# Reordered engine lists and 55 products of zeros in an attention and expert layer

## The diff under test

The tables of beats get new numbers for every operation on every engine, so each engine's list has another order; the operations, tiles and semaphores stay. GpSimd sets a tile `blank` to zero, and TensorE multiplies it by itself (128 rows, 512 columns, bf16, into `ps_pv`) 13 times at its start, 18 times before the first step of maxima, and twice in each of the first 12 steps: 55 products in all. Nothing reads their result.

```diff
@@ -38,33 +38,39 @@
 BY_PAIR = dict(
-    load_x=-1520, load_tokens=92, expand=(-190, -179, -167, -156, -145, -134, -122, -111, -100, -89, -77, -66),
-    project=(-548, -514, -499, -410), values=-227,
-    split_x=-1248, high_qk=(-451, -316), copy_v=-79,
-    term=(-529, -497, -401, -364),
-    low_x=-675, rotate=(-478, -348), low_qk=(-391, -286), add_bo=502)
+    load_x=-1250, load_tokens=18, expand=(-506, -497, -282, -238, -167, -121, -116, -103, -87, -38, -35, -31),
+    project=(-528, -471, -462, -415), values=-180,
+    split_x=-1082, high_qk=(-408, -356), copy_v=-55,
+    term=(-469, -430, -411, -383),
+    low_x=-787, rotate=(-561, -434), low_qk=(-399, -382), add_bo=575)
 BY_BATCH = dict(
-    set_max=338, load_w=370,
-    attend=(1, 36, 130, 174, 209, 248), turn_max=310, times_v=(676, 690, 726, 769), turn_o=814, turn_attn=857,
-    project_o=938, turn_x1=1098, route=1136,
-    exponent=(441, 482, 522, 560, 598, 636), copy_max=330, copy_o=795, copy_attn=868, norm1=1037, copy_x1=1118,
-    high_w=230,
-    take_max=(22, 34, 60, 120, 155, 168, 194, 213, 234, 261, 274, 288), normalise=826, residual1=950, shift1=1015,
-    copy_logits=1150, low_w=250,
-    cut=(463, 535, 548, 590, 621, 659), root1=1000)
+    set_max=261, load_w=357,
+    attend=(42, 87, 157, 191, 228, 247), turn_max=334, times_v=(699, 724, 739, 779), turn_o=820, turn_attn=873,
+    project_o=958, turn_x1=1105, route=1148,
+    exponent=(450, 469, 524, 611, 682, 711), copy_max=419, copy_o=773, copy_attn=957, norm1=1044, copy_x1=1135,
+    high_w=435,
+    take_max=(77, 96, 121, 180, 185, 264, 267, 299, 302, 312, 322, 330), normalise=895, residual1=998, shift1=1067,
+    copy_logits=1192, low_w=586,
+    cut=(424, 431, 503, 507, 516, 540), root1=893)
 FIRST_BY_ACT = (1, 3, 5, 7, 9, 11)
+WARM_FIRST = 13
+WARM_MAXIMA = 18
+WARM_STEPS = (2,) * 12
 W_PARTS = 4
@@ -74,28 +80,30 @@
 CHUNKS = ((0, 8), (8, 16))
-BY_CHUNK = dict(save_scores=380, turn_scores=340, routing_exp=14, copy_scores=360,
-                routing=tuple(4 + 16 * k for k in range(18)))
-BEGIN = 16 * FRAME + 480
+BY_CHUNK = dict(
+    save_scores=868, turn_scores=570, routing_exp=103, copy_scores=617, routing=(42, 101, 106, 107, 108, 143, 149,
+    159, 163, 192, 222, 226, 226, 246, 302, 358, 361, 415))
+BEGIN = 16 * FRAME + 657
 PAIR_FRAME = 512
 UNIT = 32
 HIDS = 4
 PARTS = 4
 EXPERT_LAYER = dict(
-    load_scores=tuple(UNIT * (4 * k + 8) - PAIR_FRAME for k in range(PARTS)), store=896,
-    hidden=tuple(UNIT * i for i in range(UNITS)), add_unit=tuple(UNIT * (i + 3) for i in range(UNITS)), turn_y=704,
-    split_x1=288 - PAIR_FRAME, relu=tuple(UNIT * i for i in range(UNITS)),
-    hidden_high=tuple(UNIT * (i + 1) for i in range(UNITS)), norm2=832,
-    low_x1=320 - PAIR_FRAME, hidden_low=tuple(UNIT * (i + 2) for i in range(UNITS)),
-    scale_y=tuple(UNIT * (2 * e + 5) for e in range(EXPERTS)), moments2=768, shift2=820,
-    add_y=tuple(UNIT * (2 * e + 6) for e in range(EXPERTS)), root2=800)
+    load_scores=(-306, -148, -23, 101), store=852,
+    hidden=(0, 0, 12, 70, 99, 138, 169, 177, 201, 279, 297, 309, 357, 365, 427, 434), add_unit=(79, 100, 138, 174,
+    213, 262, 269, 298, 326, 359, 372, 443, 461, 482, 515, 554), turn_y=681,
+    split_x1=-251, relu=(-23, 12, 61, 95, 110, 133, 167, 203, 238, 266, 287, 328, 370, 391, 424, 441),
+    hidden_high=(10, 52, 70, 104, 136, 152, 199, 207, 259, 292, 351, 353, 395, 433, 463, 472), norm2=818,
+    low_x1=-214, hidden_low=(21, 60, 94, 141, 193, 202, 247, 267, 269, 322, 368, 401, 435, 454, 487, 524),
+    scale_y=(127, 205, 290, 302, 407, 465, 539, 601), moments2=771, shift2=797,
+    add_y=(151, 298, 302, 329, 424, 479, 495, 621), root2=780)
 def beats(steps, stride, count, begin=0):
@@ -188,6 +196,7 @@
         ident_bf = sb("ident_bf", [P, P], BF16)
         neg_half = sb("neg_half", [P, 4])
         exp_spare = sb("exp_spare", [P, 1])
+        blank = sb("blank", [P, P], BF16)
         rank = sb("rank", [P, EXPERTS])
@@ -291,6 +300,7 @@
         w_split = sem("w_split")
         wqkv_ready = sem("wqkv_ready")
         neg_half_set = sem("neg_half_set")
+        blank_set = sem("blank_set")
         spread_cleared = [sem("spread_cleared0"), sem("spread_cleared1")]
         v_zeroed = sem("v_zeroed")
         v_cleared = sem("v_cleared")
@@ -495,6 +505,12 @@
                 pe.matmul(dst, w_low, rows_high, start=False, stop=False)
                 return pe.matmul(dst, w_high, rows_low, start=False, stop=stop)
+            def warm(count):
+                for _ in range(count):
+                    pe.matmul(ps_pv[:, 0, :], blank[:], blank[:].unsqueeze(1).to_broadcast([P, 4, P]),
+                              start=True, stop=True)
             def project(p, k):
                 i = p % 2
                 bank, full = fill("project", p, k)
@@ -528,8 +544,12 @@
                         pe.wait_ge(setup_act, 1)
                         pe.wait_ge(setup_dve, 1)
                         pe.matmul(ps_pv[:, 0, 0:D], bv_all, wo_sb[:], start=True, stop=True).then_inc(bo_full, 1)
+                        pe.wait_ge(bo_ready, 1)
+                        warm(WARM_MAXIMA)
                     if m in (0, 2) and n % 2 == 0:
                         pe.wait_ge(spread_set[n // 2 % 2][m // 2], 6 * 16 * (n // 4 + 1))
+                    if s < len(WARM_STEPS):
+                        warm(WARM_STEPS[s])
                     for half in range(2):
                         bank, before = max_bank(s, half)
                         if before:
@@ -694,6 +714,9 @@
                 for t in range(2 * TILES):
                     last = turn(ps_pv[:, 0, t * P:(t + 1) * P], z2T[:, p % 2, t * P:(t + 1) * P])
                 last.then_inc(emit_full, 1)
+            pe.wait_ge(blank_set, 1)
+            warm(WARM_FIRST)
             def at_beat(beat):
                 for n, m in due("attend", beat):
@@ -1220,6 +1243,7 @@
                 heads = v_aug[:, i, :, 0:HEADS * SLOT].rearrange("p t (h s) -> p t h s", s=SLOT)
                 pool.memset(heads[:, :, :, 16 + HD], 1.0).then_inc(v_cleared, 1)
+            pool.memset(blank[:], 0.0).then_inc(blank_set, 1)
             pool.memset(neg_half[:], -0.5).then_inc(neg_half_set, 1)
             pool.iota(rank[:], pattern=[[-1, EXPERTS]], base=EXPERTS, channel_multiplier=0,
                       allow_small_or_imprecise_dtypes=True)
```

## The computation

```python
def _L0_attn_ref(x, wq, bq, wk, bk, wv, bv, wo, bo):
    ...
    q = _apply_rope(q, cos, sin)
    k = _apply_rope(k, cos, sin)
    ...
    scores = jnp.einsum('bhqd,bhkd->bhqk', q, k) / jnp.sqrt(jnp.float32(HEAD_DIM))
    scores = scores + causal
    attn = jax.nn.softmax(scores, axis=-1)
    out = jnp.einsum('bhqk,bhkd->bhqd', attn, v)
    out = out.transpose(0, 2, 1, 3).reshape(B, S, D_MODEL)
    return out @ wo + bo

def _L0_ffn_ref(input, Wg, W1, b1, W2, b2):
    ...
    top_vals, top_idx = jax.lax.top_k(probs, TOP_K)
    ...
    h = jax.nn.relu(jnp.einsum('ebsd,edh->ebsh', xm, W1) + b1[:, None, None, :])
    y = jnp.einsum('ebsh,ehd->ebsd', h, W2) + b2[:, None, None, :]
    return jnp.sum(y * jnp.moveaxis(scores, -1, 0)[..., None], axis=0)

x = _layernorm(x + _L0_attn_ref(x, ...), axis=-1)
x = _layernorm(x + _L0_ffn_ref(x, ...), axis=-1)
```

## Baseline

| | before |
|---|---|
| median of three | 516.38 us (515.79 to 517.38) |
| profiled execution | 517.81 us, span 516.1 us |
| granted TensorE clock over the span | 0.912 |
| TensorE busy | 447.1 us (87%) |
| VectorE busy | 381.7 us (74%) |
| ScalarE busy | 323.3 us (63%) |
| GpSimd busy | 261.9 us (51%) |

### Its profile

The page is one execution under the profiler, slowest core; times in us unless marked ns, Lnnn a source line. Parts: engine busy times, 40 slices in busy tenths (PEclk is TensorE's granted clock), DMA queues, the critical chain, the costliest instruction groups (busy, mean ns, idle before and its releaser), DMA issues.

```text
span 516.1 us, 9691 instructions
## 1 busy us (share of the span) xinstructions
PE 447.1 (87%) x3524; PEld 304.4 (59%) x3524; DVE 381.7 (74%) x717; ACT 323.3 (63%) x537; POOL 261.9 (51%) x240
## 2 busy tenths in 40 slices
PE   4388988999999998899887898889898989898982
PEld 3245555565556565556554576657676767676761
DVE  5375668858886787885772279988888888888883
ACT  3103447656666663564666587678888888888881
POOL 5233456745656563573453334355555555555653
PEclk9675779989998997897998799999999999999996
DMA  4516122154240404105003402334324233333300
GB/s 129 120 42 199 51 58 70 43 125 124 51 118 10 117 23 97 31 26 125 25 3 88 80 27 64 72 82 108 101 83 100 83 103 83 103 81 102 83 21 20
DMA packets 30207, 39.64 MB, mean 77 GB/s; under 512 B 3792, under 2 KB 14032, under 8 KB 30160
## 3 DMA queue, kind: packets, MB, share of 16 engines
q1 hardware_dynamic: 29680, 38.24, 29.0%
q10 hardware_dynamic: 480, 0.79, 0.7%
HBM read 23.94 MB, written 2.23 MB: 51 GB/s over the span
## 4 chain that ended last, share of the span: by engine, by line
PE 45%; DVE 21%; ACT 12%; issue 10%; POOL 8%; DMA 2%; SPq 0%; POOLq 0%; ACTq 0%; DVEq 0%
PE ps_pv L615 8%; PE ps_max L561 7%; DVE row_max L931 6%; POOL probs L1205 5%; DVE spread L1056 5%; PE ps_max L541 4%; ACT probs L778 3%; PE ps_pass L494 3%; PE ps_score L494 3%; PE ps_max L494 2%; ACT spread L849 2%; PE ps_max L496 2%; PE ps_max L495 2%; PE ps_score L495 2%; PE ps_score L496 2%
## 5 line engine op out<-in xcount | busy, mean ns | idle before, releaser
L931 DVE TENSOR_REDUCE row_max<-ps_max 128x2 f32<-128x512 f32 (+1 forms) x192 | 126.3, 685 | 46.0 <-PE ps_max L561 46.0
L778 ACT ACTIVATE probs<-ps_score 128x1024 f32<-128x1024 f32 x96 | 98.2, 1023 | 90.9 <-PE ps_score L581 90.6
L1056 DVE TENSOR_TENSOR spread<-probs,spread 128x512 fp32r<-128x512 f32 x128 | 111.3, 879 | 25.6 <-ACT spread L849 25.2
L1205 POOL TENSOR_TENSOR probs<-probs 128x512 f32<-128x512 f32 x56 | 87.0, 1554 | 80.3 <-DVE probs L1068 80.2
L1187 POOL TENSOR_SCALAR_AFFINE_SELECT probs<-probs 128x512 f32<-128x512 f32 (+1 forms) x96 | 77.2, 808 | 93.2 <-ACT probs L778 92.9
L842 ACT ACTIVATE probs<-ps_max,b_sb 128x512 f32<-128x512 f32 x128 | 88.1, 688 | 36.0 <-PE ps_max L496 34.5
L849 ACT ACTIVATE spread<-probs 128x512 fp32r<-128x512 f32 x128 | 79.7, 624 | 0.0
L494 PE MATMUL ps_score<-spread,w_high 128*128 128x512 f32 x128 | 54.4, 425 | 17.6 <-DVE spread L1056 16.6
L541 PE MATMUL ps_max<-mask_bf,ident_bf 128*128 128x256 bf16 (+1 forms) x192 | 53.1, 333 | 16.7 <-DVE row_max L931 9.9
L615 PE MATMUL ps_pv<-probs,v_aug 128*32 128x256 f32 (+1 forms) x1024 | 59.5, 370 | 4.3 <-POOL probs L1187 4.3
L561 PE MATMUL ps_max<-spread 31*128 31x128 f32 (+1 forms) x512 | 57.9, 326 | 3.7 <-ACT probs L778 2.9
(11 more groups left out here) (111 smaller groups left out, 679.2 us busy)
## 6 DMA issues: line engine op xcount, KB each, us to landing
early<-score_rows SPq DMA_DIRECT2D x32, 512.0 KB, 4.9
spread<-parts SPq DMA_DIRECT2D x90, 128.0 KB, 2.7
early<-in_xT SPq DMA_DIRECT2D x8, 256.0 KB, 3.0
x_bo<-in_x SPq DMA_DIRECT2D x8, 256.0 KB, 2.8
out<-probs SPq DMA_DIRECT2D x8, 256.0 KB, 5.1
spread<-neg_max SPq DMA_DIRECT2D x64, 4.0 KB
x1T<-in_w SPq DMA_DIRECT2D x1, 1024.0 KB, 5.7
spread<-parts ACTq DMA_DIRECT2D x6, 128.0 KB, 4.2
```

The lines of the kernel that those rows point to most:

```text
L778: act.activation(probs[:, n % 2, m * 2 * BANK:(m + 1) * 2 * BANK], ps_score[:].rearrange("p a b -> p (a b)"), ACT.Exp, scale=SCALE).then_i ...
L931: dve.tensor_reduce(out=dst, in_=ps_max[:, bank, :].rearrange("p (g q) -> p g q", q=q), axis=AXIS.X, op=ALU.max).then_inc(max_read[bank], 1)
L1056: dve.tensor_tensor(hid_low[:, u % HIDS, :], hid[:, u % HIDS, :], hid_high[:, u % HIDS, :].bitcast(F32), ALU.subtract).then_inc(hid_split, 1)
L1205: pool.tensor_tensor(z2T[:, p % 2, :], before, y_scaled[:, n % 2, :], ALU.add).then_inc(y_added, 1)
```

## Measured

Faster: a run takes 5.2% less time than it did.

The changed kernel takes 489.23 us (488.61 to 492.24, four executions) against 516.77 us, a ratio of 0.948 with an interval of 0.944 to 0.952: 27.5 us faster. The profiled execution took 489.46 us, with a span of 487.7 us.

The account below looks back on a forecast made before the run. The prediction took TensorE to bound the kernel around the change, at lowered clocks in attention. Its terms, -6 + 3 - 7 - 2 = -12 us, led from 516.4 to 504 us, between 488 and 519 us; faster 0.68, slower 0.25.

Parts of the forecast that it names:

- The start: Attention's beginning, 26 to 52 us: 6 of 9.6 us of lost clock come back, less 3 us of zero products in the way.
- The new order between the steps: Later attention, 52 to 300 us: real full-array products moved between steps win back about a quarter of 27 us, 7 us.
- The strongest way to the other side: Strict lists: an entry ahead of its input stops everything behind it; extra waits and zeros paid in full give 528 us.
- VectorE's maxima take over, so not more: Attention stage: once TensorE's products get shorter, VectorE's maxima become the limit, so the new order gains no more than 7 us.
- The expert stage: 16.6 us of TensorE's waits hang on VectorE's low halves; reordering all engines may remove or add some, counted as 2 us gained.
- the two clock terms: Attention stage: 6 us of clock back at the start less 3 us for zeros, and 7 us from the new order.

## Looking back

### Why the direction was right and the size wrong

The prediction forecast 504 us, 12 us faster; the kernel took 489.2, 27.5 us faster. The main cause was named: TensorE lost clock in the attention stage, and less of it is lost now. The granted clock over the span rose from 0.912 to 0.956. Both parts of the change are needed: with the zeros alone the kernel took 513.0 us, with the new lists alone 503.2, with both 489.2. Through the eight middle batches of attention the clock was 0.92 before, 0.96 with the zeros alone, 0.94 with the lists alone and 1.00 with both.

What a hundredth of clock is worth can be read from executions of one kernel that differ in nothing else: with TensorE's old order put back into the changed kernel, ten executions had spans from 511.6 us at 0.945 to 518.9 us at 0.926, 3.8 us for each hundredth. By that, 4.4 hundredths are an estimate of 17 us of the 28 us in the span, and the other 11 us are left for shorter waits at the same clock. The prediction's terms, one by one:

- **The start: 6 us back, less 3 us for the zeros, so 3 us net.** Measured 9.6 us to the first exponent of the third batch. The zeros carry it: alone on the old lists they bring 8.8 us there, and taken out of the changed kernel they cost 7.9 us there. These are single executions, and the mark moves from one to another: with only the expert stage put back, nothing ahead of the mark differs from the changed kernel, and it came 4.2 us later, with one batch at a clock of 0.80. The term was mis-sized twice. The two zero products in each step cost 0.44 us a step, 5.3 us in all, but part of that lay in waits: TensorE's waits for row maxima from 23 to 60 us fell from 3.2 to 0.2 us. And the clock was low not only from 26 to 52 us. Before the change it was 0.69 from 23 to 78 us, 0.31 x 55 = 17 us of lost clock, where the prediction counted 9.6; the row that it rested on ended too early:

```profile
23.00:78.00 55.00, 50.07 (x390) 30.04 (x394) 34.36 (x59) 19.06 (x27) 22.99 (x23) 0.69 0.34 95
```

- **The new order between the steps: 7 us.** The premise of the prediction was that full-array products now stand between the steps. They did before: only 18 of TensorE's 306 attention entries moved. So here the mechanism was wrong, and not only the size. The eight batches in the middle gained 16.3 us: some 10 us by a higher clock (0.92 to 1.00), some 6 us by shorter waits (two batches at full clock took 29.2 us before and 27.6 after). The end of the stage gave 4.6 us back, at a clock of 0.85 over 93 us where it was 0.88 over 89; why was not tested.
- **What the lists do instead** was not foreseen, and it is two things. TensorE's few moves put `project_o` (a batch's output projection) ahead of the second projection of a pair and ahead of the values, and the last projection ahead of a `times_v`; VectorE reads `project_o` first to match. With these moves undone on both engines the changed kernel took 497.6 us. Its eight middle batches still ran at a clock of 1.00, but two of them took 29.1 us instead of 27.6. So the matched moves are worth 8 us, by shorter waits. The remaining 15 us down from the zeros alone (513.0 us) belong to all other moved entries, those of the expert stage included; in the middle they hold the clock and hardly shorten a batch at full clock. Among the old lists with zeros the same moves were worth nothing (515.4 us).
- **One order on two engines.** The strongest way to the other side, an entry that stops everything behind it, was real, though it did not come true in this kernel. With the moves undone on TensorE alone all the gain was lost (517.6 us): TensorE then filled the two shared banks in one order and VectorE read them in the other, and in five of the eight pairs a projection came to wait, 2.5 us in the trace. 20 of those 28 us were the disagreement. The kernels before and after both agree, so this explains no part of the 27.5 us; it shows what one half of the moves costs without the other.
- **VectorE's maxima take over, so not more.** Not so: over the eight middle batches VectorE's busy share rose from 77 to 89%, and TensorE's from 92 to 96%; TensorE still bounds the batch. The cap that held the estimate down was argued, not read from the room that was left.
- **The expert stage: 2 us.** Measured 7.1 us from its first hidden product on: the second pair takes 26.5 us instead of 29.4, each later one 25.0 instead of 25.4. TensorE's idle time ahead of the second layer's products fell from 17.6 to 11.8 us, the part of it that waits for VectorE's low halves from 16.6 to 7.7 us. The mechanism was right, and the term too small. Part of the 7.1 us may come from where the stage begins, since less of attention's work now lies behind that product; with the 4.6 us that the end of attention gave back, 2.5 us are left.

The failed step is thus the sizing of the two clock terms, and behind the second a wrong premise. The stretch of low clock was cut too short (3 us net forecast, 9.6 measured), and the reordering was judged by what it was thought to do with TensorE's full-array products, not by comparing every engine's list (7 us forecast, 16.3 measured in the middle batches). The Trainium skill, "TensorE: Matmul & The Clock Gate", in its part on the clock gate, says that the throttled state is the default and that activity releases it. This case's traces agree: the products behind the zeros start 0.23 us apart instead of 0.42.

Not settled is which of the other moved entries (73 of VectorE's less the five undone, 42 of ScalarE's, 28 of GpSimd's) hold the clock in the middle batches. Moving the split of the expert weights alone among the old lists did not help: a batch that took 14.9 us at full clock took 15.3, and the ratio was 0.989. Their combinations were not tried. Why the clock falls in one batch and not in another is not settled either.

### What to carry to other kernels

When two engines hand over through a small ring of banks, the filler's order and the reader's order are one decision: change both or neither. Here the filler's half alone gained nothing among the old lists, and the reader's half alone lost all 28 us among the new ones. Before sizing a reordering, compare each engine's list entry by entry; a premise about one engine can hide that the moves are on the others. Where a low clock is the cost, find its whole stretch from the trace, and try products that nothing reads in the waits that precede it. Where the gain is clock, compare several executions before putting a few microseconds down to an entry.

### What the runs showed of the hardware that was not expected

- Products of zeros raised the clock. With 13 of them from 1.1 us on, the first real products started 0.23 us apart; without them 0.43 us apart (starts at 7.75 and 8.18 us). The recorded clock of the kernel before reads 1.00 from 7 to 12.7 us all the same, so at the start the distance between products tells more than the record.
- Being busy does not hold the clock. From 248 to 264 us of the changed kernel, TensorE was busy 14.4 of 16 us with scores of 32 rows, `times_v` into 32 columns and small products, all at half clock:

```profile
248.00:264.00 16.00, 14.42 (x112) 9.53 (x112) 2.76 (x9) 8.37 (x12) 6.45 (x8) 0.50 0.69 132
```

  The Trainium skill, "TensorE: Matmul & The Clock Gate", in its part on oscillation, ties the fall to idle gaps of TensorE. The fall itself came behind short gaps: from 244 to 248 us TensorE was busy 2.1 of 4 us. But in the stretch shown no gap was longer than 1.2 us, and the clock stayed at half; here the measurement decides.
- One program on one core can have different clocks from run to run: 0.922 to 0.951 for the old lists with zeros, with 12.5 us between their spans, where the kernel before stayed between 0.903 and 0.922. A small change to a kernel near the edge needs more than one execution to be judged.
- A wait of 2.5 us can cost more than itself. The batch with it, which takes 14.2 to 14.5 us with both orders old, took 16.6 us where the clock stayed at 1.00, and 18.0 us where it fell to 0.91.
